# A pipelined decoder kernel: the carry of the first attention summed from its own exps and moved to the experts' second PSUM bank, and the key-score masks stacked as halves of 256 columns

**Trace summary.** The page is one execution under the profiler, slowest core; times in us unless marked ns, Lnnn a source line. Parts: engine busy times, 40 slices in busy tenths (PEclk is TensorE's granted clock), DMA queues, the critical chain, the costliest instruction groups (busy, mean ns, idle before and its releaser), DMA issues.

```text
span 1753.5 us, 35483 instructions
## 1 busy us (share of the span) xinstructions
PE 1381.6 (79%) x13578; PEld 909.3 (52%) x13578; DVE 1035.3 (59%) x2595; ACT 778.1 (44%) x1431; POOL 619.7 (35%) x1179
## 2 busy tenths in 40 slices
PE   3675778878898788888888888978898888988564
PEld 2443445555565455555565565655565555665432
DVE  3443456465666666666766667666666666656353
ACT  2322444544455444644455444643555445534131
POOL 3413232253234523354334523353233533243321
PEclk9666889998999899998999899998999899999565
DMA  4001000000000000000000000000000000000000
GB/s 124 1 14 33 7 1 13 18 1 1 13 13 7 1 13 7 19 1 1 13 19 7 2 13 7 19 1 1 14 18 7 1 1 7 13 1 19 1 7 7
DMA packets 34295, 20.56 MB, mean 12 GB/s; under 512 B 14416, under 2 KB 34000, under 8 KB 34128
## 3 DMA queue, kind: packets, MB, share of 16 engines
q1 hardware_dynamic: 31712, 17.38, 3.6%
q10 hardware_dynamic: 2416, 0.91, 0.2%
HBM read 16.18 MB, written 2.10 MB: 10 GB/s over the span
## 4 chain that ended last, share of the span: by engine, by line
PE 32%; DVE 15%; issue 15%; POOL 8%; ACT 5%; DVEq 0%; POOLq 0%; ACTq 0%
PE pR L475 6%; DVE sc L1174 4%; PE pY L624 3%; PE pR L521 3%; DVE smax L1184 3%; POOL Pq L991 2%; ACT P L824 2%; PE pO L543 1%; PE pA L650 1%; PE pR L662 1%; PE pO L534 1%; PE pA L651 1%; PE pA L652 1%; PE pM L449 1%; PE pO L593 1%
## 5 line engine op out<-in xcount | busy, mean ns | idle before, releaser
L824 ACT ACTIVATE P<-pR 120x512 f32<-120x512 f32 (+1 forms) x384 | 208.4, 594 | 361.8 <-PE pR L521 361.1
L1012 POOL TENSOR_TENSOR rstd<-ve,half 128x1 f32<-128x1 f32 x96 | 54.8, 570 | 602.1 <-DVE ve L1261 602.1
L1184 DVE TENSOR_REDUCE smax<-sc 128x8 f32<-128x960 f32 (+1 forms) x192 | 224.5, 1169 | 2.1 <-issue 0.6
L624 PE MATMUL pY<-w,ffn_buf 128*128 128x128 f32 (+1 forms) x1536 | 219.3, 287 | 8.2 <-DVE ffn_buf L1337 6.2
L1174 DVE TENSOR_TENSOR sc<-pR,mask 128x480 f32<-128x480 f32 x256 | 155.3, 647 | 98.4 <-PE pR L490 53.6
L624 PEld LDWEIGHTS pY<-w,ffn_buf 128*128 128x128 f32 (+1 forms) x1536 | 193.8, 197 | 18.1 <-issue 9.0
L953 POOL TENSOR_SCALAR split<-qk 128x128 f16<-128x128 f32 (+1 forms) x288 | 89.8, 337 | 231.3 <-ACT vaug L799 135.3
L1174 DVE TENSOR_TENSOR sc<-pR,causal 128x512 f32<-128x512 f32 x128 | 82.1, 683 | 88.2 <-POOL Pq L991 53.3
L475 PE MATMUL pR<-ident_big,mp 128*120 128x512 f16 x256 | 108.0, 422 | 31.2 <-DVE sc L1174 31.1
L809 ACT ACTIVATE splitT<-pM 128x1024 f16<-128x1024 f16 x96 | 98.7, 1029 | 75.9 <-PE pM L462 75.8
L534 PE MATMUL pO<-P,vaug 120*32 120x128 f32 (+1 forms) x3072 | 119.7, 304 | 9.0 <-ACT P L824 8.9
(11 more groups left out here) (257 smaller groups left out, 2984.3 us busy)
## 6 DMA issues: line engine op xcount, KB each, us to landing
x0T<-in_xT SPq DMA_DIRECT2D x8, 256.0 KB, 2.9
x<-in_x SPq DMA_DIRECT2D x8, 256.0 KB, 3.2
out<-yout SPq DMA_DIRECT2D x8, 256.0 KB, 2.3
ctxBT<-in_ctxT SPq DMA_DIRECT2D x8, 240.0 KB, 2.8
ctxET<-in_ctxT SPq DMA_DIRECT2D x8, 240.0 KB, 2.6
mask<-in_mask SPq DMA_DIRECT2D x8, 240.0 KB, 2.7
ffn_buf<-in_w SPq DMA_DIRECT2D x1, 1408.0 KB, 9.1
ffn_buf<-in_v SPq DMA_DIRECT2D x1, 1408.0 KB, 9.1
```

The lines of the kernel that those rows point to most:

```text
L624: last = pe.matmul(pY[:, 128 * b:128 * b + 128], Hh[0:m, c % 4, 128 * b:128 * b + 128], w2[0:m, e, q, :], start=(q == 0 and b == 0), stop= ...
L824: act.activation(P[0:mw(st), j, :, :], bank_of("T", k, j)[0:mw(st), :].rearrange("p (g c) -> p g c", g=NQ), ACT.Exp).then_inc(s_exp, 1)
L1184: dve.tensor_reduce(smax[:, u % 2, js, :], sc[:, js, :, 0:mw(st)], AX.X, ALU.max).then_inc(s_max, 1)
```

**Old kernel.**

- time, median of 3 runs: 1769.96 us (1767.21 to 1770.49)
- profiled execution: its time, its span: 1755.68 us, 1753.5 us
- busy share PE, PEld, DVE, ACT, POOL: 79%, 52%, 59%, 44%, 35%
- chain that ended last: PE, DVE, issue, POOL, ACT: 32%, 15%, 15%, 8%, 5%
- granted clock of PE, mean: 0.9 of full speed

**Reference program.**

```python
# A: the carry term
att = softmax(scores); awc = att * exp(index_decays)        # per row of a segment
pcs = awc.sum(axis=-2)                                      # weights of the 64 keys of segment 0, per head
w = pcs / (pcs.sum(axis=-1, keepdims=True) + 1e-5)
kv = einsum('bhrs,bshd,bshe->brhde', w, k, v); out_lin = q @ kv
y = tw * out_t + (1.0 - tw) * out_lin                       # then y @ Wc.T, residual, norm
# B and E: masked cross-attention, 120 keys, softmax(q k^T + mask) v, Wo, residual, norm
# between B and E: 8 experts (gelu(x w1) * (x v1)) w2 for top 2, and another mixing layer; after E: an fp8 product
```

**Change tried.** The mask: the contraction of 128 rows now holds 64 queries' large parts above the same 64 queries' small parts, and the scaled identity holds both scales; one matmul of 256 columns writes the mask for half of the queries of a bank, so two of 256 stand where two of 512 stood. For this the masks are loaded twice with their halves stacked (four more DMAs per group), and GpSimd makes the parts in two passes of four operations per group, in steps 4 and 6 of a round, where there was one.

The carry: VectorE sums A's own exps of segment 0 (64 x 16 x 64 numbers) at the end of the step before the back, so that the weights of the carry are there when the back begins. The carry's five stages go through pB; in those steps three of the experts' four products use pA. The order of the queues changes: the carry begins the step, its stages stand between the experts' products, values and scores, front_xT moves ahead of the third expert product, and A's back_yT, back_out and back_res come earlier in the same step.

```diff
+def bank_of_product(i, p, x):
+    v = slot_at(i, p - 3)
+    return (0, 0, 1, 0)[x] if v and v[0] == "A" else x % 2
...
 # TensorE
-                for part, scaled in enumerate((ident_big, ident_small)):
-                    pe.matmul(r, mp0[:, part, :] if st == "B" else mp1[:, n % 2, part, b, :],
-                              scaled[:].unsqueeze(1).to_broadcast([128, NQ, 128]),
-                              start=part == 0, stop=False, skip_group_check=True)
+                for q in range(2):
+                    pe.matmul(r[:, :, SEG * q:SEG * q + SEG], mp0[:, q, :] if st == "B" else mp1[:, n % 2, q, b, :],
+                              ident_parts[:].unsqueeze(1).to_broadcast([128, NQ, SEG]),
+                              start=q == 0, stop=False, skip_group_check=True)
...
                 pe.wait_ge(s_rl, n * NB + (b + 1))
-                pe.wait_ge(s_first_exp, n * NB + (b + 1))
-                pe.wait_ge(s_yo, k + 1)
+                expert_bank_free(pe, "C", n, b)
...
-                        last = pe.matmul(pO[32 * j:32 * j + 32, 0:SEG], carry_block(g, j), Pq[:, b % 2, j, g, :],
+                        last = pe.matmul(pB[32 * j:32 * j + 32, 0:SEG], carry_block(g, j), Pq[:, b % 2, j, g, :],
...
                 if g: scores_split(g)
+                if v: back_pcs(v)
                 expert_products(i, p, 0)
                 if v: values(v)
+                if v: back_pcs_T(v)
                 expert_products(i, p, 1)
                 if g: scores(g, 0)
                 if v: back_oT(v)
+                if v: back_kv(v)
                 if h: queries_T(h, g)
                 misc_product(i, p, 0)
+                if f: front_xT(f, g, h)
+                if v: back_lin(v)
                 if gates: expert_products(i, p, 2)
                 else: expert_out_product(expert_out(i, p, 0))
-                if f: front_xT(f, g, h)
                 if early: back_yT(v)
-                if v: back_pcs(v)
                 if gates: expert_products(i, p, 3)
                 else: expert_products(i, p, 2)
                 if h: scores_T(h, 0)
                 if f: front_proj(f)
                 if early: back_out(v)
-                if v: back_pcs_T(v)
+                elif v: back_yT(v)
                 if gates: expert_out_product(expert_out(i, p, 0))
                 else: expert_products(i, p, 3)
                 if g: scores(g, 1)
-                if v: back_kv(v)
                 misc_product(i, p, 1)
+                if v and not early: back_out(v)
                 expert_out_product(expert_out(i, p, 1))
-                if v: back_lin(v)
                 if h: scores_T(h, 1)
-                if v and not early: back_yT(v)
                 misc_product(i, p, 2)
-                if v and not early: back_out(v)
...
 # VectorE
+            def first_sum(slot):
+                st, b, n, k, u = slot
+                if st != "A":
+                    return
+                na = n * NB + b
+                dve.wait_ge(s_first_exp, na + 1)
+                dve.tensor_reduce(zq[:, 0], Pq[0:SEG, b % 2], AX.X, ALU.add).then_inc(s_zq, 1)
+                dve.wait_ge(s_zq, 2 * na + 1)
+                dve.reciprocal(zq[:, 1], zq[:, 0]).then_inc(s_zq, 1)
+                dve.wait_ge(s_zq, 2 * na + 2)
+                reach(dve, s_pcsT, na)
+                dve.tensor_tensor(carry_diagonal(), zq[:, 1].rearrange("p j g -> p g j"),
+                                  decay[:].rearrange("p (g j) -> p g j", g=NQ), ALU.mult).then_inc(s_rl, 1)
...
                 expert_hidden(i, p, 0)
+                if v: back_vp(v)
                 expert_hidden(i, p, 1)
                 if g: scores(g, 0)
                 if v: back_y(v)
+                if v: back_kvm(v)
                 if c: last_norm(c)
                 misc_product(i, p, 0)
                 misc(i, p, 0)
+                if v: back_ylin(v)
...
                 misc_product(i, p, 1)
                 misc(i, p, 1)
+                if v and not early: back_res(v)
                 expert_weigh(expert_out(i, p, 1))
-                if v: back_ylin(v)
                 misc_product(i, p, 2)
-                if v and not early: back_res(v)
                 if g: maxima(g, 1)
+                if h: first_sum(h)
                 misc(i, p, 2)
...
 # GpSimd
-                if p == 4 and group_at(i, 2) is not None:
-                    mask_parts(group_at(i, 2))
+                if p in (4, 6) and group_at(i, 2) is not None:
+                    mask_parts(group_at(i, 2), p // 2 - 2)
```

More of the change, by code:

```diff
@@ L88, in expert_out, with expert_bank_uses @@
     return (n, c) if 0 <= n < NG else None
+def bank_of_product(i, p, x):
+    v = slot_at(i, p - 3)
+    return (0, 0, 1, 0)[x] if v and v[0] == "A" else x % 2
+def expert_bank_uses():
+    uses = []
+    for i, p in PROGRAM:
+        v = slot_at(i, p - 3)
+        uses += [(1, "C", v[2], v[1])] if v and v[0] == "A" else []
+        n, r = expert_step(i, p)
+        if n is not None:
+            uses += [(bank_of_product(i, p, x), "V" if r % 2 else "G", n, 4 * (r // 2) + x) for x in range(4)]
+    return uses
 PROGRAM = [(i, p) for i in range(LAST + 1) for p in range(STEPS if i < LAST else TAIL)]
@@ L116 @@
 SLOTS = [slot for i, p in PROGRAM if (slot := slot_at(i, p))]
+EXPERT_USES = expert_bank_uses()
+EXPERT_BANK = {use[1:]: use[0] for use in EXPERT_USES}
+BEFORE = {use[1:]: next((u[1:] for u in EXPERT_USES[:at][::-1] if u[0] == use[0]), None)
+          for at, use in enumerate(EXPERT_USES)}
 E_END = {n: max(k for st, b, m, k, u in SLOTS if (st, m) == ("E", n)) for n in range(NG)}
@@ L150, in decoder @@
         ident16 = sb("ident16", [128, 128], F16)
-        ident_big = sb("ident_big", [128, 128], F16)
-        ident_small = sb("ident_small", [128, 128], F16)
+        ident_parts = sb("ident_parts", [128, SEG], F16)
         ident_bf = sb("ident_bf", [128, 128], BF16)
@@ L157, in decoder @@
         mrest = sb("mrest", [128, NB, S2])
-        mask0_rest = sb("mask0_rest", [128, S2])
+        mask0_twice = sb("mask0_twice", [128, 2, S2])
+        mask0_rest = sb("mask0_rest", [128, 2, S2])
+        mask1_twice = sb("mask1_twice", [128, 2, NB, S2])
+        parts_of = sb("parts_of", [128, 2])
         causal = sb("causal", [128, 128])
@@ L213, in decoder @@
         rz = sb("rz", [128, 2, H])
+        zq = sb("zq", [SEG, 2, NJ, NQ])
         carry_w = sb("carry_w", [128, NQ * (NJ * 32 + 1)])
@@ L270, in decoder @@
         s_pv, s_pv_ev, s_oT = sem("s_pv"), sem("s_pv_ev"), sem("s_oT")
-        s_mp, s_mpt, s_zero = sem("s_mp"), sem("s_mpt"), sem("s_zero")
+        s_mp, s_mpt, s_zero, s_mask1b = sem("s_mp"), sem("s_mpt"), sem("s_zero"), sem("s_mask1b")
+        s_parts_of = sem("s_parts_of")
         s_rz, s_rzt, s_yo = sem("s_rz"), sem("s_rzt"), sem("s_yo")
-        s_rl, s_pcs, s_vp, s_kv, s_kvm, s_lin, s_lin_ev = (sem(n) for n in (
-            "s_rl", "s_pcs", "s_vp", "s_kv", "s_kvm", "s_lin", "s_lin_ev"))
+        s_zq, s_rl, s_pcs, s_vp, s_kv, s_kvm, s_rsum, s_lin, s_lin_ev, s_ylin = (sem(n) for n in (
+            "s_zq", "s_rl", "s_pcs", "s_vp", "s_kv", "s_kvm", "s_rsum", "s_lin", "s_lin_ev", "s_ylin"))
         s_y = sem("s_y")
@@ L322, in bank_free, with expert_bank, expert_bank_free @@
                     eng.wait_ge(s_ddve, DDVE * n + {2: 1, 3: 3, 5: 7, 6: 8, 7: 9, 9: 13, 10: 14, 11: 18}[part])
+        def expert_bank(what, n, c):
+            return (pA, pB)[EXPERT_BANK[what, n, c]]
+        def expert_bank_free(eng, what, n, c):
+            if BEFORE[what, n, c] is None:
+                return
+            what, n, c = BEFORE[what, n, c]
+            if what == "G":
+                eng.wait_ge(s_gelu, n * NC + (c + 1))
+            elif what == "V":
+                eng.wait_ge(s_h, n * NC + (c + 1))
+            else:
+                eng.wait_ge(s_ylin, n * NB + (c + 1))
         def heads(t):
@@ L361, in load_E @@
                 sp.dma_start(ctxET[:, :, 0:S2], ctxT_d[bass.ds(n * NB, NB)].rearrange("b d t -> d b t")).then_inc(s_ctxE, 16)
-                reach(sp, s_mp, 2 * n)
                 if n:
@@ L365, in load_E @@
                 sp.dma_start(mask1[:], mask1_d[bass.ds(n * NB, NB)].rearrange("b o t m -> t (b o) m")).then_inc(s_mask1, 16)
+                reach(sp, s_mp, 2 * n)
+                for q in range(2):
+                    for r0 in (0, SEG):
+                        sp.dma_start(mask1_twice[r0:r0 + SEG, q],
+                                     mask1_d[bass.ds(n * NB, NB)].rearrange("b o t m -> t (b o) m")[SEG * q:SEG * q + SEG])\
+                            .then_inc(s_mask1b, 16)
             def store(n):
@@ L376, in _ @@
                 (bias[:].rearrange("p m c -> p (m c)"), bias_d.partition_broadcast(128)),
+                (mask0_twice[0:SEG], mask0_d[0, 0].rearrange("(q t) m -> t q m", q=2)),
+                (mask0_twice[SEG:128], mask0_d[0, 0].rearrange("(q t) m -> t q m", q=2)),
             ):
@@ L403, in _ @@
             sp.wait_ge(s_yout_free, 16 * (NG + 1))
-        n_const = 16 * 14
```

(85 more changed lines are left out.)

1 line of the change is left out of this document (removed).

**After the run.** Change in run time: +4.6%.

The changed kernel took 1854.43 us (median, 1850.9 to 1858.19) against 1769.52 us before: 85 us slower, a ratio of 1.0462 with a 95% interval from 1.0437 to 1.0486. The profiled execution has a span of 1856.4 us, 103 us more than before. The profiled execution of the kernel before was one of its fastest (1755.68 us, granted clock 0.900), while 36 others took 1755.5 to 1781.0 us at 0.883 to 0.899, so a comparison with that one profile makes the later clocks look a little worse than they are.

The account below looks back on a forecast made before the run. TensorE was taken to bound the changed stretches, the rest being hand-over between engines in fixed order. From 1770 us, 35 for the masks and 15 net for the carry were subtracted, giving 1720 us, range 1680 to 1755.

Parts of the forecast that it names:

- The carry begun earlier takes away most of its waits: TensorE's carry: with the chain begun a step earlier and independent work between stages, most waiting goes, about 45 us gained.
- The two named waits: TensorE's waits of 36.8 us for the carry's elementwise product and 17.9 us for the values' result before it.
- VectorE's sum costs 25 us as work on the path: VectorE's new sum, reciprocal and product: about 1.6 us, 32 times, 51 us of work, half on the path, 25 us.
- The masks give 35 us: TensorE's 512 mask matmuls, 105 us of the chain: halved columns take away about 52 us, 35 us counted as gained.
- waits at the score banks: TensorE reaches its waits for VectorE to clear score banks sooner (31 us before the mask matmuls), returning some of 52 us.
- The transpose of the next attention's input: The transpose that waits 37.4 us for A's norm moves ahead of an expert product, adding perhaps 5 us.
- the way to end slower: Lighter TensorE at the lower clock for 5% more span, score evictions delayed 51 us: about 1790 us; slower given 0.09.

**Why the prediction was wrong.**

The main cause of the outcome: the change makes TensorE wait, at the head of 32 steps, for a sum that stands near the end of VectorE's queue of the step before. It stood there 91.2 us (32 times, 2.85 us each), and in 24 of the 32 places its clock was at half afterwards. With that wait taken away and the order of the queues and VectorE's sum kept (the carry's weights were constants there), the kernel took 1760.9 us instead of 1854.4. With the wait moved behind the first expert product and the values, and nothing left out, it took 1761.0 us. The stacked masks are no part of the loss: alone they made the kernel 15 us faster, and the carry's new place alone made it 125 us slower.

**The carry begun earlier takes away most of its waits, a gain of about 45 us: this step failed.** The two named waits did go, from 54.7 to 12 us, but beginning earlier put the carry's first products at the head of the step, where nothing could cover them. The sum of the prediction had no term for TensorE waiting there; 91.2 us were measured. I gave the step a gain without asking when its operand is ready. The trace of the kernel before had the answer: in the same 32 steps VectorE ended its last maximum 1.5 us, on average, after TensorE had ended the next step's transposes, so it was already behind at that point. Here is one, VectorE first:

```profile
821.44 1.15 DVE L1184 TENSOR_REDUCE smax<-sc 128x8 f32<-128x960 f32 x1
```
```profile
820.19 0.61 PE L462 MATMUL pM<-ident,split 128*128 128x128 f16 x8
```

TensorE is done with the transposes at 820.80, VectorE with the maximum at 822.59; 1.6 us of sum behind it would give the weights some 3.4 us late there. On average 1.5 + 1.6 us, 32 times, makes 99 us: an estimate from those two numbers, and 91.2 us were measured. In the changed kernel VectorE was 1.2 us behind on average, not 1.5, which is about the difference. The Trainium skill (TensorE: Matmul & The Clock Gate, Step-by-step: what each phase is for) states that TensorE's matmuls stay in program order. The Trainium skill (TensorE: Matmul & The Clock Gate, Architectural detail: the array is 16× 32×32, not 1× 128×128) states that VectorE's queue is strict first in, first out. The trace agrees: in the changed kernel the experts' product (845.26 us) and the values (846.71 us), which need nothing of the carry, started only after its products (844.25 us), and the sum (842.50 us) only behind the maximum (841.37 us).

**VectorE's sum costs 25 us as work on the path (half of its 51 us): wrong in kind.** The sum itself was sized right (1.20 us, 1.6 us with reciprocal and product), but as work it is free. With the sum kept and not waited for, the kernel took 1760.9 us; with the sum left out too, 1764.6 us. Only its place before a waiting TensorE counts.

**The masks give 35 us: the mechanism was right, the size was not, and the reason given for what would be lost of the 52 us was the smaller one.** With the masks changed alone the kernel took 1753.2 us, 15 us under the kernel before. I had taken 17 us off for waits at the score banks. Those grew by 6 us; but the granted clock fell, from a mean of 0.890 over 17 executions to 0.870 over 8, where about 52 us of columns had gone. By an estimate from these clocks and TensorE's busy share of 78%, that is about 25 us of matmul time. In the profiled pair TensorE's busy time fell by 7 us only, at 0.900 and 0.865.

**The transpose of the next attention's input, moved ahead of an expert product, costs 5 us: far too little.** With the carry's weights not waited for, the waits at this transpose were 90.8 us, against 46.0 us before. Together with waits of 28.8 and 15.1 us at the experts' two banks, 1.4 and 1.0 us before, this took up what the carry's shorter waits gave. That kernel's 1760.9 us are no better than the 1753.2 us with the masks alone, nor are the 1761.0 us of the kernel with the carry behind the values. So the carry's new place has no gain here even without its fault. Which of the new waits would have to go for it to gain was not tried.

**The granted clock was named as the way to end slower, and it carried part of the loss, but by another mechanism.** The prediction priced it with a lighter TensorE and with VectorE's evictions coming late, about 1790 us. The loss came with a stand in a fixed place. Without the wait TensorE was busy 50 us less with the same matmuls, and idle 45 us less. The split between the two is read from one profiled execution each. With eight idle matmuls put into each wait, the clock rose from 0.851 to 0.875, and the kernel took 1830.9 us, 24 us less than without them: so much at least is the clock's own. The Trainium skill (TensorE: Matmul & The Clock Gate, A second HAM failure mode: psum-queue depth-cycling) describes a kernel whose clock swings between the levels because TensorE pauses often between groups of matmuls; the traces here agree in direction, with 553 us at half clock with the stand and 426 us without.

**What to carry to other kernels.**

An operation that is begun earlier on one engine gains only if its operand is there. Before moving it to the head of a step, compare in the old trace where the engine that makes the operand stands at that moment. With in-order queues, put a product that may have to wait behind work that doesn't need it: moved back behind the first expert product and the values, this carry gave back 93 us, more than the 85 us that the whole change had lost. And count two things for such a wait, its length and the clock after it. Here 91 us of waiting were taken away: as other waits grew, only 45 us of idle time went, and 50 us of busy time went with them.

**What the runs showed of the hardware.**

More TensorE work can make a kernel faster: 256 additional matmuls of 128x512, whose results nobody reads, took the changed kernel from 1854.4 to 1830.9 us, as the clock stood at 0.875 of full speed instead of 0.851.

TensorE's clock fell where it stood waiting: in 32 waits of 1.2 to 3.6 us it was at half level in 5 as they began and in 24 as they ended.

Less TensorE work can go with a lower clock: with about 52 us of mask columns less, the granted clock was 0.865 to 0.875 in 8 executions instead of 0.883 to 0.894 in 17, and the time fell by 15 us. That the one caused the other was not tested by itself.
